# A residual block: the layer-1 adds of groups 0 to 13 move to an accumulating DMA, their high parts from GpSimd to VectorE

### What does this kernel compute?

```python
def _gn(v, G=32, eps=1e-5):           # 32 groups of the last axis, mean and var over (1, 2, 4)
    ...
    return ((g - m) / jnp.sqrt(s + eps)).reshape(v.shape)

def _conv(x, kernel_w, kernel_b):     # kernel_w: (128 * 7, 128)
    kern = jnp.einsum('bchw,fc->bfhw', x, kernel_w) + kernel_b[None, :, None, None]
    kern = kern.reshape(B, O, K, H, W)
    return jnp.einsum('bchw,bokhw->bohw', x, kern)   # = sum_c x * (sum_k kern)

x = x + _conv(_gn(x), w0, b0)
x = x + _conv(_gn(x), w1, b1)
```

### Which lines change?

For layer 1 and groups 0 to 13, the multiply writes its result to a ring of four SBUF tiles y in place of PSUM, and GpSimd, three jobs later in its own order, issues one DMA that adds the y tile to x in SBUF. TensorE may then write the PSUM unit again after the multiply. VectorE makes the high parts of these 14 groups, three jobs ahead, where GpSimd made them one job ahead. Groups 14 and 15 and layer 0 stay as they were, but for how their adds are counted.

```diff
+ADD_BY_DMA = tuple(range(14))
+DMA_ADD_BEHIND = 3
+HI1_ON_DVE = ADD_BY_DMA
+HI1_DVE_AHEAD = 3
+Y_RING = 4
...
+        def wait_z_free(e, p, a):
+            if p >= 0 and by_dma(p):
+                e.wait_ge(y_ready, UNITS * p + a + 1)
+            elif p >= 0:
+                e.wait_ge(added, added_count(p, a))
...
             for g in range(GROUPS - 1):
-                sp.wait_ge(added, UNITS * (slot[1, g] + 1))
+                if g in ADD_BY_DMA:
+                    sp.wait_ge(y_added[g], 16)
+                else:
+                    sp.wait_ge(added, added_count(slot[1, g], 1))
                 sp.dma_start(out[g], x_sb[:, g]).then_inc(stored, 16)
...
+            def add_by_dma(p):
+                g = jobs[p][1]
+                pool.wait_ge(y_ready, UNITS * (p + 1))
+                nc.gpsimd.dma_start(x_sb[:, g], y_sb[:, g % Y_RING], accum_op=ALU.add).then_inc(y_added[g], 16)
             for p, (layer, g) in enumerate(jobs):
+                if p >= DMA_ADD_BEHIND and by_dma(p - DMA_ADD_BEHIND):
+                    add_by_dma(p - DMA_ADD_BEHIND)
                 ahead = p + 1
-                if ahead < len(jobs) and jobs[ahead][0] == 1 and jobs[ahead][1] not in HI1_ON_ACT:
+                if ahead < len(jobs) and jobs[ahead][0] == 1 and jobs[ahead][1] not in HI1_ON_ACT + HI1_ON_DVE:
...
+            for p in range(len(jobs) - DMA_ADD_BEHIND, len(jobs)):
+                if by_dma(p):
+                    add_by_dma(p)
...
-                wait(pe, added, UNITS * (p - 1) + a + 1)
+                wait_z_free(pe, p - 1, a)
...
-                z = z_ps[:, a, :, 0:Z_COLS]
-                nc.vector.scalar_tensor_tensor(out=z, in0=z, scalar=beta[:, column:column + 1],
+                z = to = z_ps[:, a, :, 0:Z_COLS]
+                if by_dma(p):
+                    if g >= Y_RING:
+                        dve.wait_ge(y_added[g - Y_RING], 16)
+                    to = unit_of(y_sb[:, g % Y_RING], a)
+                nc.vector.scalar_tensor_tensor(out=to, in0=z, scalar=beta[:, column:column + 1],
...
+            def split_hi1(g):
+                dve.wait_ge(added, added_count(slot[0, g], 1))
+                wait_hi_free(dve, 1, g)
+                nc.vector.tensor_scalar(hi_of(1, g), x_sb[:, g], 1.0, None, ALU.mult).then_inc(hi1_from_dve, 1)
             for p, (layer, g) in enumerate(jobs):
+                q = p + HI1_DVE_AHEAD
+                if q < len(jobs) and jobs[q][0] == 1 and jobs[q][1] in HI1_ON_DVE:
+                    split_hi1(jobs[q][1])
                 wait_step(dve, plan.chain_of[layer, g], "beta")
                 for a in range(UNITS):
                     multiply(p, a)
                     steps_due(GAPS * p + 2 * a)
-                    add(p, a)
+                    if not by_dma(p):
+                        add(p, a)
```

More of the change, by code:

```diff
@@ L138, in build @@
         s_sb = sb("s_sb", [C, S_RING, N])
+        y_sb = sb("y_sb", [C, Y_RING, N])
         act_junk = sb("act_junk", [C, 2, N], BF16)
@@ L185, in build @@
         hi1_ready = sem("hi1_ready")
+        hi1_from_dve = sem("hi1_from_dve")
         first_lo_ready = sem("first_lo_ready")
@@ L194, in build @@
         added = sem("added")
+        y_added = [sem(f"y_added{g}") for g in ADD_BY_DMA]
         stat_ready = sem("stat_ready")
@@ L217, in wait_hi @@
         def wait_hi(e, layer, g):
-            if layer == 1 and g not in HI1_ON_ACT:
-                e.wait_ge(hi1_ready, g + 1 - sum(i < g for i in HI1_ON_ACT))
+            if layer == 1 and g in HI1_ON_DVE:
+                e.wait_ge(hi1_from_dve, HI1_ON_DVE.index(g) + 1)
+            elif layer == 1 and g not in HI1_ON_ACT:
+                e.wait_ge(hi1_ready, g + 1 - sum(i < g for i in HI1_ON_ACT + HI1_ON_DVE))
             else:
@@ L226, in wait_hi_free, with by_dma, added_count @@
                 e.wait_ge(prod_ready, UNITS * (slot[layer, g - HI_RING[layer]] + 1))
+        def by_dma(p):
+            layer, g = jobs[p]
+            return layer == 1 and g in ADD_BY_DMA
+        def added_count(p, a):
+            return sum(1 if a == 0 and q == p else UNITS for q in range(p + 1) if not by_dma(q))
+        def wait_z_free(e, p, a):
[3 more added lines that the diff above has]
+                e.wait_ge(added, added_count(p, a))
         def unit_of(tile, a):
@@ L252, in _ @@
                 part = slice(UNIT * a, UNIT * (a + 1))
-                sp.wait_ge(added, UNITS * slot[1, last] + a + 1)
+                sp.wait_ge(added, added_count(slot[1, last], a))
                 sp.dma_start(out[last][:, part], x_sb[:, last, part]).then_inc(stored, 16)
@@ L269, in split_hi @@
                 else:
-                    act.wait_ge(added, UNITS * (slot[0, g] + 1))
+                    act.wait_ge(added, added_count(slot[0, g], 1))
                     nc.scalar.activation(hi_of(1, g), x_sb[:, g], ACT.Copy).then_inc(hi_ready, 1)
@@ L332, in _ @@
                                     pattern=[[-1, C]], channel_multiplier=1).then_inc(ident_ready, 1)
+            def add_by_dma(p):
+                g = jobs[p][1]
+                pool.wait_ge(y_ready, UNITS * (p + 1))
+                nc.gpsimd.dma_start(x_sb[:, g], y_sb[:, g % Y_RING], accum_op=ALU.add).then_inc(y_added[g], 16)
             for p, (layer, g) in enumerate(jobs):
+                if p >= DMA_ADD_BEHIND and by_dma(p - DMA_ADD_BEHIND):
+                    add_by_dma(p - DMA_ADD_BEHIND)
                 ahead = p + 1
-                if ahead < len(jobs) and jobs[ahead][0] == 1 and jobs[ahead][1] not in HI1_ON_ACT:
+                if ahead < len(jobs) and jobs[ahead][0] == 1 and jobs[ahead][1] not in HI1_ON_ACT + HI1_ON_DVE:
                     nxt = jobs[ahead][1]
-                    pool.wait_ge(added, UNITS * (slot[0, nxt] + 1))
+                    pool.wait_ge(added, added_count(slot[0, nxt], 1))
                     wait_hi_free(pool, 1, nxt)
```

### What does the profiler show before the change?

One profiled execution on the slowest core, in us unless ns is written; L12 is line 12 of the kernel. 1 busy time (PEld: TensorE's weight loads), 2 busy tenths in 40 slices (PEclk: granted clock), 3 DMA queues, 4 the chain that ended last, 5 costly groups with the idle time before them and its releaser, 6 DMA issues.

```text
span 139.2 us, 2222 instructions; the slowest of 8 cores (133.5 to 139.5 us)
## 1 busy us (share of the span) xinstructions
PE 116.6 (84%) x672; PEld 107.3 (77%) x672; DVE 117.2 (84%) x301; ACT 102.1 (73%) x153; POOL 100.2 (72%) x53
## 2 busy tenths in 40 slices
PE   5953999379979797998998899889998889979850
PEld 4733799389978796987987889888987789877740
DVE  1256939975699759999999999999999999999992
ACT  3255969899689997998998979779447973564400
POOL 2006073799777949798799999799999679999000
PEclk9995599955599959999999999999999999999996
DMA  3999999999300400310340040044400005345454
GB/s 99 224 296 284 311 342 350 330 318 314 119 0 0 169 0 0 134 40 0 145 196 0 0 170 4 2 169 177 169 0 0 2 16 202 144 173 218 203 216 188
DMA packets 5339, 19.93 MB, mean 143 GB/s; under 512 B 848, under 2 KB 848, under 8 KB 5328
## 3 DMA queue, kind: packets, MB, share of 16 engines
q1 hardware_dynamic: 5328, 19.80, 40.5%
HBM read 10.36 MB, written 9.44 MB: 142 GB/s over the span
## 4 chain that ended last, share of the span: by engine, by line
DVE 55%; PE 22%; issue 10%; DMA 6%; POOL 3%; SPq 1%; DVEq 0%; POOLq 0%
DVE z_ps L526 30%; DVE x_sb L534 17%; PE z_ps L412 9%; DMA b_in<-b 6%; PE s_ps L400 5%; PE z_ps L419 4%; PE stat_ps L382 2%; POOL x_lo L351 2%; DVE w_sum L445 1%; DVE mean_w L485 1%; DVE stat_ps L479 1%; POOL x_hi L340 1%; DVE squared_mean L470 1%; DVE beta L508 1%; PE stat_ps L384 1%
## 5 line engine op out<-in xcount | busy, mean ns | idle before, releaser
L351 POOL TENSOR_TENSOR x_lo<-x_sb,x_hi 128x1152 fp32r<-128x1152 f32 x31 | 82.7, 2676 | 21.8 <-ACT x_hi L267 13.2
L526 DVE SCALAR_TENSOR_TENSOR z_ps<-z_ps,beta,s_sb 128x576 f32<-128x576 f32 x64 | 52.3, 818 | 8.3 <-PE z_ps L412 7.7
L298 ACT ACTIVATE s_sb<-s_ps,s_bias,inv_var 128x1152 f32<-128x1152 f32 x32 | 41.8, 1307 | 18.6 <-PE s_ps L400 9.9
L534 DVE TENSOR_TENSOR x_sb<-z_ps,x_sb 128x576 f32<-128x576 f32 x64 | 48.2, 754 | 1.1
L412 PE MATMUL z_ps<-x_hi,wt_hi 128*128 128x288 f32 x128 | 30.8, 323 | 8.5 <-DVE x_sb L534 8.4
L281 ACT ACTIVATE act_junk<-x_sb 128x1152 bf16<-128x1152 f32 x31 | 35.7, 1153 | 1.5 <-DMA x_sb<-x 1.5
L412 PEld LDWEIGHTS z_ps<-x_hi,wt_hi 128*128 128x128 f32 x128 | 22.1, 197 | 13.4 <-issue 13.1
L412 PE MATMUL z_ps<-x_hi,wt_lo 128*128 128x288 f32 x128 | 28.0, 301 | 0.0
L412 PE MATMUL z_ps<-x_lo,wt_hi 128*128 128x288 f32 x128 | 28.0, 301 | 0.0
L400 PE MATMUL s_ps<-x_hi,ones 128*128 128x384 f32 x96 | 23.8, 359 | 2.2 <-DVE x_lo L544 1.2
L400 PE MATMUL s_ps<-x_lo,ones 128*128 128x384 f32 x96 | 23.4, 354 | 0.0
(11 more groups left out here) (46 smaller groups left out, 63.4 us busy)
## 6 DMA issues: line engine op xcount, KB each, us to landing
x_sb<-x SPq DMA_DIRECT2D x16, 576.0 KB, 16.4
out<-x_sb SPq DMA_DIRECT2D x15, 576.0 KB, 2.9
w_in<-w SPq DMA_DIRECT2D x2, 448.0 KB, 8.1
out<-x_sb SPq DMA_DIRECT2D x2, 288.0 KB, 2.1
b_in<-b SPq DMA_DIRECT2D x2, 3.5 KB, 9.6
```

The lines of the kernel that those rows point to most:

```text
L298: nc.scalar.activation(s_sb[:, p % S_RING].rearrange("p (k n) -> p k n", k=S_BANKS), s_ps[:, :, 0:S_COLS], ACT.Identity, scale=inv_var[:, ...
L351: nc.gpsimd.tensor_tensor(x_lo[:, p % LO_RING], x_sb[:, g], hi_of(layer, g).bitcast(F32), ALU.subtract).then_inc(lo_ready, 1)
L526: nc.vector.scalar_tensor_tensor(out=z, in0=z, scalar=beta[:, column:column + 1], in1=unit_of(s_sb[:, p % S_RING], a), op0=ALU.add, op1=AL ...
L534: nc.vector.tensor_tensor(xs, z, xs, ALU.add).then_inc(added, 1)
```

### How fast was the old version?

| what | before |
|---|---|
| time, median of 3 runs (range) | 142.63 us (142.19 to 144.15) |
| profiled execution, span of its slowest core (all cores) | 139.2 us (133.5 to 139.5) |
| TensorE matmul busy | 116.6 us (84%) |
| VectorE busy | 117.2 us (84%) |
| ScalarE busy | 102.1 us (73%) |
| GpSimd busy | 100.2 us (72%) |
| chain that ended last: VectorE, TensorE, issue, DMA, GpSimd | 55%, 22%, 10%, 6%, 3% |
| DMA bytes, mean rate | 19.93 MB, 143 GB/s |

### Did it help?

Slower: a run takes 14.1% more time than it did.

| what | before | after |
|---|---|---|
| time, median (range) | 142.41 us (141.48 to 144.15) | 161.93 us (161.08 to 162.58) |
| ratio to before, 95% interval | | 1.141 [1.136, 1.147] |
| span of the slowest core | 139.5 us | 160.2 us |
| last VectorE instruction ends (trace of the slowest core) | 136.9 us | 155.4 us |
| from there to the end of the span | 2.6 us | 4.8 us |

(The slowest core before has a span of 139.5 us; the 139.2 us named ahead of the prediction are another core's, whose VectorE and GpSimd were busy just as long.) The change makes the kernel 19.5 us slower. The computing itself ends 18.5 us later, and the tail of transfers is only 2.2 us longer.

What follows compares the result with a forecast made beforehand. VectorE was taken as the bound, TensorE next. TensorE's spare 5 us in three stretches plus 2 to 3 us around them made 7 to 8 us; half, 3 to 4 us, was expected, giving 139.3 us, range 135 to 147.

Steps and rivals of the forecast that it cites:

- VectorE is the fullest engine, TensorE next: From 60 us on: VectorE busy 19.44 and 19.67 of 20 us; TensorE close behind, waiting mostly for adds that free PSUM units.
- VectorE sheds 0 to 11 us: VectorE loses 28 adds, 21.1 us, and gains 14 high parts costing 10.6 to 21.1 us; most shed in the last eight slots.
- twice the adds' pace: Fast case for VectorE's 14 high-part copies: 10.6 us in all, against 1508 ns each, 21.1 us, at the adds' pace.
- GpSimd, even at the same price each, is no worse off: GpSimd sheds 14 high parts of 1161 ns, 16.3 us, and issues 14 transfers instead, at most at the same price each.
- TensorE may restart after the multiply, 0.75 us sooner: In layer-1 units moved to DMA adds, TensorE may restart after the multiply, 0.75 us sooner per unit; not all counts.
- 3 to 4 us gained: Whole kernel: half of the 7 to 8 us that could go before TensorE limits; faster by over 2% given 0.50.
- The strongest way to the other side: Last eight slots: transfers of about 6 us against 3.1 us slots stall VectorE, delay stores; about 149 us; slower given 0.25.

### Why was the prediction wrong?

Main cause. The changed kernel takes 161.9 us instead of 142.4 because it ties GpSimd to VectorE. GpSimd works in order; its issue of the add of a layer-1 job waits for that job's multiply, and the low part of the job three further stands behind this add. The loop (from the start of the multiply to that of the issue 1.1 us, to the subtraction that makes the low part 0.6, to the channel sums 3.0, through the products to the next such multiply 2.2, together 6.9 us) covers two jobs, 3.47 us each against 3.09 us before. And GpSimd, let go late by VectorE's own multiply, is in the middle of its subtractions when VectorE comes to its next copies of high parts: five of 14 copies, 0.75 us each when free, were blocked, up to 5.1 us, 11.3 us in all. What shows it is that issuing the adds five jobs behind, with six y tiles in place of four and nothing else changed, took GpSimd's wait for y (17.7 us named) away and shortened the copies from 21.8 to 13.8 us: VectorE's last instruction ended at 139.2 in place of 155.4 us (136.9 us before the change), and the kernel took 154.4 us. Cutting the transfers to an 18th of their bytes while the wait stayed left 159.5 us. TensorE's clock is a smaller part: on core 7 it stayed at 1.00 from 60 us on, and VectorE still ended 14.5 us later than on the same core before; the slowest core, with a mean of 0.868 over its span, ended 4.6 us after core 7. How the 16.2 us divide between loop and blocked copies stays open, for they act together: with a copy that can't be blocked but takes 1.34 us, loosening the wait moved VectorE's end by only some 5 us, which leaves up to 11 us to the blocked copies and the clock, as an estimate.

Point by point:

- "VectorE is the fullest engine, TensorE next": true of the kernel before. It led to a sum of engine loads, which left out that the change ties GpSimd's order to VectorE's.
- "VectorE sheds 0 to 11 us": it shed nothing; busy time rose from 117.2 to 119.9 us. The size assumed for a free copy was right at its fast end (twice the adds' pace; 0.75 us measured), but the forecast left out that the copy can be blocked. The high parts on VectorE with all adds left there cost 8.0 us on their own (149.6 us), as VectorE then had 10.5 us more and was full.
- "GpSimd, even at the same price each, is no worse off": this is the step that failed. GpSimd stood idle for 26.2 us ahead of its 14 issues, and the low parts behind them came late. The price of an issue was right (0.97 us against the 1.16 us high part, and 96.7 us busy after 100.2), but not its wait. The instruction put into GpSimd's queue waits for VectorE, three jobs back, and holds every low part behind it. The forecast counted what the queue does, not what it waits for.
- "TensorE may restart after the multiply, 0.75 us sooner": possible by the code, but TensorE's wait for VectorE ahead of the first products of a unit rose from 8.5 to 13.5 us (8.9 of it for adds, 4.5 for multiplies), as the restart waits for the late VectorE.
- "3 to 4 us gained": it was 19.5 us lost, outside the range of 135 to 147 us.
- "The strongest way to the other side: an accumulating transfer takes two stores' time or more and the ring of four y tiles makes VectorE wait": the size was well judged, the place wrong. A transfer landed in 5.1 us, and the 14 held all 16 DMA engines for 26.8% of 160.2 us, 3.1 us each, against 1.5 us for a store (before, from 110 to 125 us, share 0.30 of 15 us for three stores). But no wait of VectorE for the ring stands in the changed kernel's trace, and cutting the transfers to 64 columns gained 2.4 us. Only when computing was quick again, with the adds issued five jobs behind, did volume bind in the last eight jobs: six adds at 3.1 us and eight stores at 1.5 us are 31 us, against eight jobs of 3.1 to 3.2 us, and the tail grew to 13.3 us. With the transfers cut there too, the kernel took 146.3 us.

Even that kernel, with most of each add left out, stays 4.6 us above the one before, though VectorE has 5.4 us less work: GpSimd still waits 16.2 us in total for high parts that VectorE makes at the head of its own jobs. The adds by DMA with the high parts left on GpSimd were not tried.

### What carries over to other kernels?

When work moves to another in-order queue, read first what the new instruction waits for and what stands behind it in that queue; its busy time says little. Place the wait so far behind that it is always met, and then check the transfers' volume in the densest stretch. Before a copy is given to VectorE in its fast form, see whether GpSimd is in a long instruction at that moment; here that made a copy of 0.75 us last up to 5.1 us.

### What did the runs show of the hardware?

- A float32 copy of 128 x 1152 in SBUF takes VectorE 0.75 us alone, and up to 5.1 us where GpSimd subtracts two SBUF tiles; the form that also writes its sum took 1.34 to 1.35 us in all 28 copies of two kernels. By the Trainium skill (SBUF — State Buffer, Who interferes with whom) tensor_scalar in its two-port mode and a GpSimd instruction exclude one another, and the form that writes its accumulator has no such mode. The traces of both forms agree: the first was held up in five of 14 copies of the changed kernel, the second in none. The section lets the one that issues first have its whole instruction; the measured wait was longer than that: the copy of 5.11 us, begun during one subtraction, was passed over by the next.
- VectorE's adds and multiplies, which read PSUM and at most one SBUF tile, held 0.75 and 0.82 us in the changed kernel, at most 0.76 and 0.83, while GpSimd was busy for 96.7 us of 160.2.
- An accumulating transfer of 576 KB within SBUF took twice the DMA engines' time of a store to HBM (3.1 against 1.5 us) and 4.8 us at the least, 5.1 us in the median, to land in the changed kernel; one of 32 KB landed in 2.4 us. By the Trainium skill (DMA: Bandwidth & Descriptors, Anatomy of one DMA) a GpSimd-issued transfer takes 2.0 us and its bytes at 436 GB/s, as an estimate 3.4 and 2.1 us; the small one is near that, the large one isn't.
- Its issue takes GpSimd 0.88 us. The subtraction right behind it is recorded with 2.96 instead of 2.68 us, but its record begins 0.27 us before the issue's ends (96.37 + 0.88 against 96.98), so the pair takes 3.57 us, as 0.88 and 2.68 add up to.
- TensorE's granted clock differed between cores with the same waits: in the changed kernel it was 1.00 from 80 to 144 us on core 7, and went from 1.00 to 0.50 on core 4 after waits of 2.7, 2.9, 2.8 and 2.1 us that end at 90.75, 112.07, 134.11 and 144.35 us.
